# Building the destination one-hot of an edge step on ScalarE instead of VectorE

## The edit

`hot_t` of step n + 2 is made by ScalarE in two passes over 128x2048: the square of (destination − partition number), then Relu(1 − square). VectorE's comparison goes. On ScalarE it stands behind the exponentials and the rescale of step n + 1, ahead of the second half of that step's `hot`. A constant column of negated partition numbers and one semaphore are new.

```diff
@@ constants
+                pool.iota(T.neg_col[:, :], pattern=[[0, 1]], base=0, channel_multiplier=-1,
+                          allow_small_or_imprecise_dtypes=True).then_inc(made, 1)
@@ edge_pass, block.vector
-            def one_hot_t(n, u):
-
-                need(dve, S.tables[u], TABLES * landed(n, u))
-                need(dve, S.er_ready, N0 + n)
-                dve.tensor_scalar(S.hot_t[:, :], S.loc_row[:, u, :], T.col[:, 0:1], None,
-                                  ALU.is_equal).then_inc(S.hot_t_ready, 1)
-
...
                 if has(1):
                     below_max(n + 1, nxt)
-                if has(2):
-                    one_hot_t(n + 2, nxt2)
                 if has(0):
                     add_sums(n, u, 3, 4, d)
...
-            one_hot_t(0, 0)
             logits(0, 0)
@@ edge_pass, block.scalar
+            def one_hot_t(n, u):
+
+                need(act, S.tables[u], TABLES * landed(n, u))
+                need(act, S.er_ready, N0 + n)
+                nc.scalar.activation(S.hot_t[:, :], S.loc_row[:, u, :], ACT.Square, bias=T.neg_col[:, 0:1]
+                                     ).then_inc(S.squared_t, 1)
+                need(act, S.squared_t, N0 + n + 1)
+                nc.scalar.activation(S.hot_t[:, :], S.hot_t[:, :], ACT.Relu, scale=-1.0, bias=T.one[:, 0:1]
+                                     ).then_inc(S.hot_t_ready, 1)
+
...
                     weights_of(n + 1, nxt)
                     rescale(n + 1, nxt)
+                if not isinstance(n, int) or n + 2 < NG:
+                    one_hot_t(n + 2, (u + 2) % GS)
+                if not isinstance(n, int) or n + 1 < NG:
                     one_hot(n + 1, nxt, 2)
                     one_hot(n + 1, nxt, 3)
...
+            one_hot_t(0, 0)
             step(-1, GS - 1)
             steps(act, NG, GS, step, tail=GS)
```

More of the change, by code:

```diff
@@ L102, in _ @@
                           allow_small_or_imprecise_dtypes=True).then_inc(made, 1)
+                pool.iota(T.neg_col[:, :], pattern=[[0, 1]], base=0, channel_multiplier=-1,
+                          allow_small_or_imprecise_dtypes=True).then_inc(made, 1)
                 pool.memset(T.one[:, :], 1.0).then_inc(made, 1)
-                pool.wait_ge(made, 5)
+                pool.wait_ge(made, 6)
             @block.sync
@@ L1048, in __init__ @@
         self.squared = sem("squared")
+        self.squared_t = sem("squared_t")
         self.squares_read = sem("squares_read")
@@ L1834, in program @@
         T.one = sb("one", [P, 1])
+        T.neg_col = sb("neg_col", [P, 1])
         T.wext = sb("wext", [P, LAYERS, FC, EXT])
```

## What the kernel has to compute

```python
for i in range(3):
    h = (x @ W[i]).reshape(6250, 8, 32)
    el = einsum('nhd,hd->nh', h, al[i]); er = einsum('nhd,hd->nh', h, ar[i])
    e = leaky_relu(el[src] + er[dst], 0.2)
    m = segment_max(e, dst)
    ex = exp(e - m[dst])
    a = ex / segment_sum(ex, dst)[dst]
    x = segment_sum(h[src] * a[:, :, None], dst) + b[i]     # then leaky_relu, but for the last
```

## The kernel as it stood

| | |
|---|---|
| time, median of 3 runs | 7941.84 us (7941.72 to 7942.7) |
| the profiled execution | 7936.73 us, span 7935.1 us |
| busy: TensorE matmul, VectorE, ScalarE, GpSimd | 69%, 63%, 39%, 66% |
| mean granted TensorE clock | 0.711 |
| sums, 128x264 f32 matmuls (L935) | 10272, mean 537 ns |
| `hot_t` built in three successive steps at | 3013.85, 3033.87, 3053.69 us |

### Profiler output for the unedited kernel

The page is one execution under the profiler, slowest core; times in us unless marked ns, Lnnn a source line. Parts: engine busy times, 40 slices in busy tenths (PEclk is TensorE's granted clock), DMA queues, the critical chain, the costliest instruction groups (busy, mean ns, idle before and its releaser), DMA issues. The chain is left out here.

```text
span 7935.1 us, 130202 instructions
## 1 busy us (share of the span) xinstructions
PE 5491.6 (69%) x21430; PEld 3821.0 (48%) x21431; DVE 4984.4 (63%) x10864; ACT 3088.5 (39%) x8603; POOL 5211.9 (66%) x5484
## 2 busy tenths in 40 slices
PE   4947777777777576766666667666667676767856
PEld 2535454445544454444444445444444444444555
DVE  5756666666666566666666666566666666665434
ACT  2434444444444344444443434434344444442122
POOL 1167777777777477777777775577777777773243
PEclk8966766776777767667676767776667767666578
DMA  2145555555555355555555553444444444443225
GB/s 68 67 133 151 150 149 148 149 150 150 150 149 144 111 150 148 150 148 149 146 148 143 148 142 102 126 135 138 136 137 137 132 134 132 134 132 108 75 94 180
DMA packets 545717, 1066.09 MB, mean 134 GB/s; under 512 B 157880, under 2 KB 328869, under 8 KB 545254
## 3 DMA queue, kind: packets, MB, share of 16 engines
q0 software_dynamic: 261984, 737.08, 35.6%
q1 hardware_dynamic: 277034, 319.60, 12.4%
q10 hardware_dynamic: 6364, 6.40, 0.2%
HBM read 943.32 MB, written 119.17 MB: 134 GB/s over the span
## 5 line engine op out<-in xcount | busy, mean ns | idle before, releaser
L641 POOL DMA_INDIRECT g_rows<-rows_d,idx x5136 | 4904.8, 955 | 1651.6 <-issue 1534.8
L935 PE MATMUL sum_ps<-g_rows,hot 128*128 128x264 f32 x10272 | 3912.5, 537 | 20.6 <-DVE acc L777 10.4
L935 PEld LDWEIGHTS sum_ps<-g_rows,hot 128*128 128x128 f32 x10272 | 2573.4, 268 | 698.0 <-issue 160.1
L777 DVE TENSOR_TENSOR acc<-acc,sum_ps 128x264 f32 x2568 | 1092.0, 425 | 962.3 <-PE sum_ps L935 828.8
L838 ACT ACTIVATE square<-row,neg_loc 128x128 f32<-128x128 f32 x5136 | 1644.6, 391 | 100.9 <-ACT hot L841 5.6
L853 ACT ACTIVATE ex_ps<-below_m 128x128 f32<-128x128 f32 x321 | 90.4, 282 | 3658.2 <-DVE below_m L753 3658.2
L761 DVE TENSOR_TENSOR g_rows<-g_rows,ex_ps 128x2048 f32<-128x2048 f32 x642 | 1463.9, 2281 | 0.0
L899 PE MATMUL turn_ps<-ident,e 128*128 128x128 f32 x321 | 136.7, 426 | 1532.6 <-DVE e L696 1532.6
L841 ACT ACTIVATE hot<-square,one 128x512 f32<-128x512 f32 x1284 | 926.8, 722 | 148.2
L899 PEld LDWEIGHTS turn_ps<-ident,e 128*128 128x128 f32 x321 | 55.7, 174 | 1656.8 <-issue 1262.8
L702 DVE TENSOR_TENSOR_SCAN er_ps<-flags,turn_ps 128x128 f32<-128x128 f32 x321 | 137.6, 429 | 969.3 <-issue 967.5
(11 more groups left out here) (259 smaller groups left out, 5223.8 us busy)
## 6 DMA issues: line engine op xcount, KB each, us to landing
loc_row<-loc_d SPq DMA_DIRECT2D x321, 512.0 KB
g_rows<-rows_d,idx POOLq DMA_INDIRECT x5136
slots_d<-blank SPq DMA_DIRECT2D x214, 258.0 KB
flags<-flag_d SPq DMA_DIRECT2D x2568, 8.1 KB
x_slots<-slots_d SPq DMA_DIRECT2D x56, 258.0 KB, 2.8
rows_d<-g_rows SPq DMA_DIRECT2D x14, 924.0 KB, 4.2
c_y<-homes_d SPq DMA_DIRECT2D x14, 896.0 KB, 10.3
chains<-chain_d SPq DMA_DIRECT2D x642, 0.5 KB
```

What stands on the lines that cost most here:

```text
L641: pool.indirect_dma_start(S.rows[:, u, t, :], None, T.rows_d[l], bass.IndirectOffsetOnAxis(ap=S.idx[:, u, t:t + 1].bitcast(U32), axis=0),) ...
L777: dve.tensor_tensor(w, w, S.sum_ps[v % SUMS][:, 0:ROW], ALU.add).then_inc(S.added, 1)
L935: i = nc.tensor.matmul(S.sum_ps[v % SUMS][:, 0:ROW], S.hot[:, u % 2, t, :], S.rows[:, u, t, :], start=(j == 0), stop=(j == BT - 1))
```

## Timing with the edit

Slower: a run takes 14.1% more time than it did.

The changed kernel takes 9064.63 us (9062.56 to 9066.18) against 7941.78 us before, a ratio of 1.1414 (95% interval 1.1395 to 1.1434). That is 1123 us more, 3.50 us for each of the 321 steps. The profiled execution of the changed kernel has a span of 9063.3 us and a mean granted TensorE clock of 0.663, where it was 0.711.

What follows compares the result with a forecast made beforehand. Gathers and the VectorE-TensorE loop were taken as nearly level, at about 20 us a step. 321 x 3.4 = 1091 us, less slack, gave about +1000 us; with a little for the clock, 9020 us (8750 to 9500).

Steps and rivals of the forecast that it cites:

- Where the passes start: ScalarE's two passes cannot start before the rescale's exponential, at about 3034.55 us in the step shown.
- How long a pass takes: Each ScalarE pass over 2048 columns was taken at 2.3 us, an estimate between 2.0 us and 2.9 us.
- The slip: TensorE's matmuls reading `hot_t`, and the sums behind them, come about 3.4 us later: 1091 us over 321 steps.
- slack against the gathers: In the edge pass, some 0.3 us a step comes off the delay, leaving about +1000 us.
- The clock: Longer TensorE idle could lower its granted clock for the twelve matmuls; a little was added for that.
- The price of the slow sums: TensorE's twelve matmuls, now 2.93 us, would take 6.4 us at the mean of 537 ns.
- VectorE's saving: Removing VectorE's comparison, 0.79 us a step, is worth little, because VectorE waits for TensorE's sums around it.
- The way it could have stayed at 7940 us: Gathers set the pace and four buffered steps hide the whole delay; chance of staying within 0.2%: 0.02.

## Looking back

### Why the prediction came out right, and which of its terms were off

The prediction was 9020 us (8750 to 9500), slower; measured were 9064.63 us. The main cause is the one it named: the one-hot `hot_t` is ready later on a chain of TensorE and VectorE that has no room for it. Two runs show this. With the same two ScalarE passes issued before the exponentials, in ScalarE's idle time, the kernel took 7869.01 us; with the passes left at their late place but VectorE's comparison feeding TensorE, it took 7951.42 us, against 7951.97 us for the kernel before. The passes themselves cost nothing measurable, waiting for them costs 1123 us. That the total came within 45 us was luck, though: two terms were off in opposite directions, the delay too large and the clock too small.

- *Where the passes start.* The prediction put the first one behind the rescale's exponential. In the trace after it starts 0.04 us after that one's start, 0.87 us after the shifted logits, as forecast.
- *How long a pass takes.* It took 2.3 us, between an extrapolation at 2.0 us and four short passes at 2.9 us. Measured: 2.02 and 2.00 us, so the straight extrapolation from 128 and 512 columns was the right one. The Trainium skill, page "ScalarE: Activation LUTs", section "What ACT_TABLE_LOAD costs", gives about 1990 ns for 2048 columns with a bias per partition, for fp32 and bf16 alike; the trace agrees with 2018 and 2002 ns.
- *The slip.* Forecast was that TensorE starts on the one-hot 3.4 us later in each step (the two times it gave are 3.3 us apart), or 1091 us, and about 1000 us after some slack against the gathers. TensorE in fact starts 5.18 us after the shifted logits, before 2.60 us (means over the 315 steps in which it follows them): about 2.6 us, or 830 us. So this term was too large by about a quarter: by some 0.6 us a step through the length of the passes, and by 0.3 us because the one step it was read from had an early start, 2.31 us after the shifted logits. The kernel with the passes ahead of the exponentials, which lacks VectorE's comparison too, is the fairer one to measure against: the late place costs 1196 us over its 7869.01 us, and the 830 us of delay and the clock's 345 us below make up nearly all of that (1175 us). The slack of 0.3 us a step does not show in that sum.
- *The clock.* The prediction saw that TensorE's longer idle time could lower its granted clock, but added only "a little" for it, some 80 us (9020 − 7942 − 1000). This is the step that was mis-sized. After a wait of about 3 us the granted clock is 0.50, the 1.2 GHz level, for most of the twelve sums that follow, which took 5.3 us in the mean in place of 2.93 us at 2.4 GHz. Four matmuls a step that nobody reads, issued inside the wait, brought the sums back to 2.93 us in most steps and the kernel from 9064.63 to 8717.92 us: about 345 us, a third of the loss, of which an earlier start of 0.1 us a step makes some 30 us. The Trainium skill, page "TensorE: Matmul & The Clock Gate", section "HAM oscillation — how this bites in real kernels", describes such a loop: a wait in every iteration lets the clock fall, so that the next piece of work starts at the low one. The trace agrees, with a granted clock of 1.00 and 0.91 in the waits of two steps and 0.50 in the sums after each.
- *The price of the slow sums.* The prediction set the twelve sums at 6.4 us if each took the mean of 537 ns. That mean is how long one matmul lasts, at either level, and their times overlap: before, twelve took 2.93 us together, 0.24 us each. At the low level they took 5.3 us.
- *VectorE's saving.* It was called worth little, since VectorE waits for sums there. With the passes ahead of the exponentials that held: VectorE's wait for the sums grew from 828.8 to 1087.6 us, by about the 253.7 us that the comparison had taken. After the change itself this wait was 2390.4 us.
- *The way it could have stayed at 7940 us*, with the gathers setting the pace and four buffered steps hiding the delay, did not come. Gathered rows that lie ready hide a delay of the gathers, not one inside the loop that consumes them: GpSimd ran ahead, filled its slots and then waited 1399.6 us for the sums.

### What to carry to other kernels

Before work moves to an idle engine, ask when that engine can begin it and who waits for the result. ScalarE had 11 us of idle time a step, but the change put the work behind the wait in which that time lay; moved ahead of that wait, the same instructions cost nothing. And where TensorE gets a new wait of a few microseconds, price the matmuls behind it at the lower clock too, from rows of the kernel that ran at that level.

### What the runs showed that was not expected

- The clock's third of the loss, above: here even matmuls that nobody reads paid for themselves where they ended before the wait did. Ten of them ended 2 us after the one-hot was ready, and the kernel was as slow as without any (9069.81 us); with four it took 8717.92 us.
- With the passes moved ahead of the exponentials the kernel was 83 us faster than before, yet the shifted logits and the next logits are 9.29 us apart in a step of it, as before (9.27 us). A part of the gain, 43 us, lies elsewhere: VectorE's gap before the first scan of a step, which the chain of waits puts to "issue". The waits for that scan, in three stretches that lie one in each layer (waited us, times, longest), of the kernel before:

```profile
DVE er_ps L702 <- issue: 276.4, 105, 3.1
...
DVE er_ps L702 <- issue: 339.0, 104, 6.2
...
DVE er_ps L702 <- issue: 336.8, 103, 6.1
```

and of the kernel with the earlier passes:

```profile
DVE er_ps L697 <- issue: 355.5, 102, 6.8
...
DVE er_ps L697 <- issue: 272.5, 104, 3.1
...
DVE er_ps L697 <- issue: 281.3, 106, 3.1
```

In most steps the gap is 2.5 us. In two layers before, and in one layer here, it is near 6 us in one step of four, which is once a round of the loop. These layers are the longest in both kernels: from the first to the last shifted logits the three layers take 2148, 2200 and 2200 us before, and 2211, 2130 and 2133 us here. The packets of the queue that loads instructions fell too, from 302 before to 182 here; they are 182 after the change as well, and 303 both in the run that kept VectorE's whole comparison beside ScalarE's passes and in the one that kept half of it. In every kernel with a comparison on VectorE the long gaps lie in the last two layers, in every one without it in the first alone. So one instruction fewer in VectorE's loop goes with a moved gap, whether that instruction did its whole work or half. That it is the loading of the program is a guess that no run here isolated.
